# Graph attention over 8,192 nodes: a reordered opening, one matmul per own tile for both scores, and smaller, evenly spread chunks of statistics

**Trace summary.** The page is one execution under the profiler, slowest core; times in us unless marked ns, Lnnn a source line. Parts: engine busy times, 40 slices in busy tenths (PEclk is TensorE's granted clock), DMA queues, the critical chain, the costliest instruction groups (busy, mean ns, idle before and its releaser), DMA issues.

```text
span 147.3 us, 2863 instructions; the slowest of 8 cores (145.5 to 147.3 us)
## 1 busy us (share of the span) xinstructions
PE 133.5 (91%) x1119; PEld 128.5 (87%) x1119; DVE 109.7 (74%) x173; ACT 93.8 (64%) x130; POOL 87.7 (60%) x121
## 2 busy tenths in 40 slices
PE   4995987767994999999999999999999999999991
PEld 3783987757994999999999999999999999999980
DVE  0958797479938999979597798699779999310453
ACT  4287536859807992998099949949995990002221
POOL 3167867199799863999989962475096807400000
PEclk9999999999999699999999999999999999999998
DMA  5899999999999999999999999999999900000111
GB/s 164 175 277 326 358 318 355 325 349 319 360 325 343 345 333 327 350 343 340 296 298 311 332 345 336 340 338 338 340 334 347 323 22 4 7 0 0 53 40 53
DMA packets 6930, 38.63 MB, mean 262 GB/s; under 512 B 768, under 2 KB 1536, under 8 KB 2944
## 3 DMA queue, kind: packets, MB, share of 16 engines
q1 hardware_dynamic: 6768, 38.34, 79.1%
q10 hardware_dynamic: 144, 0.07, 0.2%
HBM read 37.88 MB, written 0.52 MB: 261 GB/s over the span
## 4 chain that ended last, share of the span: by engine, by line
PE 46%; POOL 14%; DMA 12%; ACT 8%; DVE 8%; issue 5%; SPq 4%; POOLq 0%; DVEq 0%; ACTq 0%
PE ps L841 44%; DMA raw<-adj_t 12%; ACT gate L480 5%; POOL products L332 4%; DVE weights L636 3%; ACT h L436 3%; DVE stats L559 3%; POOL scale L323 2%; POOL x_less_one L408 2%; POOL hsum L351 2%; SPq L192 2%; POOL sources L341 1%; DVE s L566 1%; PE ps L871 1%; PE ps L862 1%
## 5 line engine op out<-in xcount | busy, mean ns | idle before, releaser
L841 PE MATMUL ps<-sources,weights 128*128 128x129 f32 x1024 | 119.5, 278 | 8.3 <-DVE weights L636 6.2
L841 PEld LDWEIGHTS ps<-sources,weights 128*128 128x128 f32 x1024 | 117.3, 194 | 10.0 <-DVE weights L636 4.9
L636 DVE SCALAR_TENSOR_TENSOR weights<-ps,beta,gate 128x1024 f32<-128x1024 f32 x63 | 78.3, 1277 | 10.2 <-ACT gate L480 9.5
L480 ACT ACTIVATE gate<-raw 128x2048 uint8<-128x2048 int32 x31 | 57.9, 1896 | 5.2 <-DMA raw<-adj_t 5.2
L332 POOL TENSOR_TENSOR products<-h,w_a 128x1024 f32<-128x1024 f32 (+1 forms) x8 | 16.7, 2092 | 13.9 <-ACT h L436 13.8
L436 ACT ACTIVATE h<-xs,shift,scale 128x128 f32<-128x128 f32 x56 | 23.0, 480 | 0.0
L341 POOL TENSOR_TENSOR sources<-h,sources 128x512 f32<-128x512 f32 x14 | 14.4, 1048 | 4.5 <-ACT beta L443 4.3
L351 POOL TENSOR_TENSOR hsum<-hsum,h 128x1024 f32<-128x1024 f32 x7 | 16.6, 2366 | 0.1
L441 ACT ACTIVATE sources<-s,d_bias,d_scale 128x8 f32<-128x8 f32 (+2 forms) x9 | 3.6, 401 | 19.7 <-DVE s L566 19.7
L566 DVE TENSOR_REDUCE s<-products 128x8 f32<-128x1024 f32 (+1 forms) x8 | 8.6, 1081 | 6.1 <-POOL products L332 6.1
L559 DVE BATCH_NORM_STATS2 stats<-xs 128x6 f32<-128x128 f32 x60 | 13.2, 278 | 0.0
(11 more groups left out here) (88 smaller groups left out, 70.5 us busy)
## 6 DMA issues: line engine op xcount, KB each, us to landing
raw<-adj_t SPq DMA_DIRECT2D x31, 1024.0 KB, 12.2
xs<-x SPq DMA_DIRECT2D x7, 512.0 KB, 16.3
raw<-adj_t SPq DMA_DIRECT2D x2, 512.0 KB, 9.2
xs<-x SPq DMA_DIRECT2D x2, 256.0 KB, 3.0
out<-late SPq DMA_DIRECT2D x2, 128.0 KB, 1.7
out<-late SPq DMA_DIRECT2D x1, 192.0 KB, 1.9
wta<-w_ta ACTq DMA_DIRECT2D x1, 65.0 KB, 3.1
wf<-w SPq DMA_DIRECT2D x1, 64.0 KB, 12.7
```

The lines of the kernel that those rows point to most:

```text
L480: nc.scalar.activation(gate[:, u % GATE_SLOTS, :, :], raw[:, u % RAW_SLOTS, :, :], ACT.Sign)\
L636: nc.vector.scalar_tensor_tensor(weights[:, j % WT_SLOTS, :], rbc, beta[:, j:j + 1], gate[:, u % GATE_SLOTS, s, :], ALU.max, ALU.mult)\
L841: return nc.tensor.matmul(acc[g][:, t - first, :], weights[:, j % WT_SLOTS, t * P:(t + 1) * P], sources[:, j, :], start=j == 0 and t == fi ...
```

**Old kernel.**

| quantity | before |
|---|---|
| time, median of 3 runs | 149.07 us (148.46 to 149.76) |
| profiled execution: time, span of its slowest core | 149.08 us, 147.3 us |
| spans of the 8 cores | 145.5 to 147.3 us |
| busy share of the span: TensorE, VectorE, ScalarE, GpSimd | 91%, 74%, 64%, 60% |
| products with the sources (L841): busy, mean of one, number | 119.5 us, 278 ns, 1024 |
| idle time of TensorE before them | 8.3 us, of it 6.2 on the weights (L636) |
| first product, last product's end | 15.09 us, 142.62 us |
| DMA, mean over the span | 262 GB/s, 38.63 MB |

**Task.**

```python
h = jnp.maximum(_layernorm(x, axis=-1), 0.0)        # x: 8192 x 128
Wh = h @ W                                          # 128 x 128
s1, s2 = Wh @ a[:128, 0], Wh @ a[128:, 0]
e = leaky_relu(s1[:, None] + s2[None, :], 0.2)
attention = softmax(where(adj > 0, e, -9e15), axis=1)   # adj: 8192 x 8192, int32
x + elu(attention @ Wh)
```

**Modification.** TensorE computes both scores of an own tile with one matmul of two columns, and the scaled first scores are turned into rows by transposes, where before rows of first scores and rows of standard deviations were made and multiplied. VectorE forms the gates of the first source tile, and GpSimd does the moments of chunk 1 at that place. GpSimd also normalises the last half of chunk 1. Moments and scales are taken chunk by chunk, statistics are spread two tiles at a time, x is loaded further back among the units, ScalarE's list puts the rows of chunk 2 behind the gates of units 6 and 7, each unit is contiguous in memory, and the last stage by groups covers four source tiles in place of eight. The diff, cut to its core:

```diff
@@ -20,15 +20,15 @@
 FIRST_SOURCES = 2
-OWN_BY_DVE = 6
+OWN_BY_DVE = 4
 UNIT_TILES = 2
...
 H_SLOTS = 3
-BATCHES = [(1, 2), (2, 3), (3, 5), (5, 7), (7, 8)]
+BATCHES = [(n, n + 1) for n in range(1, 8)]
 GROUPS = [(0, 3), (3, 5), (5, 7), (7, 8)]
-WARM_FIRST, WARM_BEFORE, WARM_TURNED, WARM_BEHIND = 14, 4, 3, 4
+WARM_FIRST, WARM_BEFORE, WARM_TURNED, WARM_SCORES, WARM_BEHIND = 10, 7, 3, 1, 3
 MOST = max(last - first for first, last in GROUPS)
@@ -177,12 +174,18 @@
         x_chunks = x.rearrange("(n p t) f -> n p t f", p=P, t=TILES)
-        adj_units = adj_t.rearrange("(n p k s) i -> n k p s i", p=P, k=CHUNK_UNITS, s=UNIT_TILES)
+        adj_units = adj_t.rearrange("(u p s) i -> u p s i", p=P, s=UNIT_TILES)
+        adj_first = adj_t[0:UNIT_TILES * P, :].rearrange("(s p) i -> p s i", p=P)
         out_rows = out.rearrange("(p t) f -> p t f", t=TILES)
@@ -193,10 +196,10 @@
                 u, slot = g % UNITS, g % RAW_SLOTS
-                sp.dma_start(raw[:, slot, :, :], adj_units[u // CHUNK_UNITS, u % CHUNK_UNITS])\
+                sp.dma_start(raw[:, slot, :, :], adj_units[u] if u else adj_first)\
                     .then_inc(raw_in[slot], 16)
-            X_BEHIND = {1: 2, 3: 3, 5: 4, 6: 5, 9: 6, 12: 7}
+            X_BEHIND = {2: 2, 5: 3, 9: 4, 13: 5, 17: 6, 21: 7}
@@ -287,12 +290,6 @@
-            def gate_first():
-                pool.wait_ge(raw_first, 16)
-                for half in range(2):
-                    nc.gpsimd.tensor_scalar(half_of(gate[:, 0, 0, :], half), half_of(raw[:, 0, 0, :], half), 0.0, None,
-                                            ALU.is_gt).then_inc(first_gate, 1)
             def own_sources(tiles):
@@ -323,10 +320,25 @@
+            def normalise_last_half_of_first():
+                tiles = range(TILES + HALF, 2 * TILES)
+                to = h[:, 1, HALF:TILES, :]
+                for j in tiles:
+                    ins = nc.gpsimd.tensor_scalar(h[:, 1, j - TILES, :], xs[:, j, :], scale[:, j:j + 1], shift[:, j:j + 1],
+                                                  ALU.mult, ALU.add)
+                link(ins)
+                link(nc.gpsimd.tensor_scalar(to, to, 0.0, None, ALU.max))
+            def h_count(n):
+                return n * TILES - HALF
             def multiply_by_a2(n, tiles):
                 part = slice(*tiles)
-                pool.wait_ge(h_ready, (n - 1) * TILES + part.stop)
+                if n == 1 and part.start == 0:
+                    pool.wait_ge(h_ready, HALF)
                 if n >= 2:
+                    pool.wait_ge(h_ready, h_count(n))
                     pool.wait_ge(reduced, n)
@@ -377,44 +389,38 @@
             bounds_and_flag()
-            gate_first()
+            moments(0)
             pool.wait_ge(own_h, OWN_BY_DVE)
...
             own_sources((0, FIRST_SOURCES)).then_inc(first_sources, 1)
-            moments(0)
-            pool.wait_ge(d_ready, 2)
             own_sources((FIRST_SOURCES, HALF)).then_inc(sources_ready, 1)
             scale_and_shift(0)
+            pool.wait_ge(d_ready, 2)
             own_sources((HALF, TILES)).then_inc(sources_ready, 1)
+            normalise_last_half_of_first()
+            multiply_by_a2(1, (HALF, TILES))
+            multiply_by_a2(1, (0, HALF))
             moments(1)
-            multiply_by_a2(1, (0, HALF))
-            multiply_by_a2(1, (HALF, TILES))
+            scale_sources(1)
             scale_and_shift(1)
-            scale_sources(1)
             add_to_sum(0)
             add_to_sum(1)
-            moments(2)
-            multiply_by_a2(2, (0, TILES))
-            scale_and_shift(2)
-            add_to_sum(2)
-            scale_sources(2)
-            multiply_by_a2(3, (0, TILES))
-            moments(3)
-            scale_and_shift(3)
-            add_to_sum(3)
-            scale_sources(3)
-            nc.gpsimd.tensor_scalar(x_less_one[:, :, :], xs[:, 0:TILES, :], -1.0, None, ALU.add).then_inc(x_less_ready, 1)
-            multiply_by_a2(4, (0, TILES))
-            moments(4)
-            scale_and_shift(4)
-            add_to_sum(4)
-            scale_sources(4)
-            for n in range(5, CHUNKS):
+            for n in range(2, CHUNKS):
                 multiply_by_a2(n, (0, TILES))
-                add_to_sum(n)
-                scale_sources(n)
+                if n + 1 < CHUNKS:
+                    moments(n)
+                    scale_and_shift(n)
+                if n == 2:
+                    scale_sources(n)
+                    add_to_sum(n)
+                else:
+                    add_to_sum(n)
+                    scale_sources(n)
+                if n == 3:
+                    nc.gpsimd.tensor_scalar(x_less_one[:, :, :], xs[:, 0:TILES, :], -1.0, None, ALU.add)\
+                        .then_inc(x_less_ready, 1)
             fold_sum()
@@ -455,18 +461,18 @@
             nc.scalar.activation(bound[:, :], squares[:, :], ACT.Sqrt, scale=float(F)).then_inc(bound_ready, 1)
-            act.wait_ge(var_ready, 1)
-            nc.scalar.activation(scale[:, 0:TILES], var[:, :], ACT.Sqrt, scale=1.0 / F).then_inc(std_ready, 1)
+            act.wait_ge(own_mean_ready, 1)
             for t in range(OWN_BY_DVE, TILES):
...
                     .then_inc(own_h_last, 1)
+            act.wait_ge(var_ready, 1)
+            nc.scalar.activation(scale[:, 0:TILES], var[:, :], ACT.Sqrt, scale=1.0 / F).then_inc(std_ready, 1)
+            act.wait_ge(own_turn_done, 2)
+            nc.scalar.copy(half_of(own_turned, 1), own_turned_ps[:, 1, :]).then_inc(own_last_turned, 1)
             nc.scalar.activation(table_loads[:, 1:2], ones[:, 0:1], ACT.Exp)
-            for half in range(2):
-                act.wait_ge(root_turned, half + 1)
-                nc.scalar.copy(half_of(root_rows, half), root_rows_ps[:, half, :]).then_inc(root_rows_ready, 1)
             act.wait_ge(lift_ready, 1)
-            act.wait_ge(own_s2, 1)
-            d_and_beta((0, FIRST_SOURCES))
+            act.wait_ge(own_scores_ready, 1)
+            d_and_beta((0, HALF))
@@ -480,26 +486,49 @@
+                def form_gate(u, s):
+                    act.wait_ge(raw_in[u], 16)
+                    nc.scalar.activation(gate[:, u, s, :], raw[:, u, s, :], ACT.Sign).then_inc(gate_ready, 1)
                 for half in range(2):
-                    act.wait_ge(z_ready, half + 1)
-                    nc.scalar.activation(half_of(rbc, half), half_of(z_rows, half), ACT.Exp, bias=beta_bias[:, 0:1],
+                    act.wait_ge(s1_rows_done, half + 1)
+                    nc.scalar.activation(half_of(rbc, half), half_of(rbc, half), ACT.Exp, bias=beta_bias[:, 0:1],
                                          scale=SLOPE - 1.0).then_inc(r_ready, 1)
-                act.wait_ge(raw_in[0], 16)
-                nc.scalar.activation(gate[:, 0, 1, :], raw[:, 0, 1, :], ACT.Sign).then_inc(gate_ready, 1)
-                act.wait_ge(own_s2, 3)
-                d_and_beta((FIRST_SOURCES, TILES))
-                form_gates(1)
+                form_gate(0, 1)
+                form_gate(1, 0)
+                form_gate(1, 1)
+                act.wait_ge(own_scores_ready, 2)
+                d_and_beta((HALF, TILES))
                 form_gates(2)
...
                 form_gates(3)
-                normalise(1, 1)
+                form_gates(4)
                 source_factors(1)
-                for n in range(1, CHUNKS):
+                form_gates(5)
+                form_gates(6)
+                normalise(2, 0)
+                form_gates(7)
+                normalise(2, 1)
+                form_gates(8)
+                source_factors(2)
+                form_gates(9)
+                normalise(3, 0)
+                form_gates(10)
+                normalise(3, 1)
+                form_gates(11)
+                form_gates(12)
+                source_factors(3)
+                normalise(4, 0)
+                form_gates(13)
+                normalise(4, 1)
+                form_gates(14)
+                form_gates(15)
+                source_factors(4)
+                normalise(5, 0)
+                for n in range(4, CHUNKS):
                     for k in range(CHUNK_UNITS):
                         form_gates(n * CHUNK_UNITS + k)
-                        if n == 1 and k < 2:
-                            normalise(2, k)
-                        if n >= 2 and k == 0 and n + 1 < CHUNKS:
+                        if k == 0 and n + 1 < CHUNKS:
                             normalise(n + 1, 1)
@@ -582,52 +610,55 @@
...
+            nc.vector.tensor_copy(half_of(own_turned, 0), own_turned_ps[:, 0, :]).then_inc(own_first_turned, 1)
             dve.wait_ge(std_ready, 1)
             nc.vector.reciprocal(scale[:, own], scale[:, own]).then_inc(own_scale, 1)
+            def own_scores(half):
+                part = slice(half * HALF, (half + 1) * HALF)
+                dve.wait_ge(own_scores_done, half + 1)
+                nc.vector.tensor_tensor(own_and_s2[:, :, part], own_scores_ps[half],
```

(193 more changed lines are left out.)

10 lines of the change are left out of this document (5 added, 5 removed).

**Predicted.** TensorE was taken to bound the kernel from tile 13 on, so tile 13's start moves the end. 149.07 + 1.1 (later tile 13) + 0.3 (clock) + 0.3 (last stage) gave about 150.8 us, range 147.0 to 153.2.

**Outcome.** Run time went up by 2.2%.

The changed kernel took 152.19 us (median of 4; 152.08 to 153.10) beside 149.22 us for the kernel before: ratio 1.0216, 95% interval 1.0156 to 1.0277, so it is slower by about 3 us; whether by more than 2% is not settled.

A forecast was written before the change was run, and what follows sets the result against it.

The forecast's parts named there:

- slower by over 1%: Whole kernel: time more than 1% above the kernel before; chance 0.46, against 0.36 within 1% and 0.18 faster by over 1%.
- a later tile 13: TensorE's start of tile 13: chunk 2's rows behind two gates put its weights near 47.2 us, 1.1 us later.
- the clock: TensorE around tile 13: longer idle time before it may lengthen the stretch at granted clock 0.67, adding 0.3 us.
- the last stage: Last stage by groups: a last chunk of four tiles leaves half the cover for turns between groups, adding 0.3 us.
- What bounds: TensorE from tile 13 on: its products bound the kernel, so only when tile 13 starts can move the end.
- the premise: TensorE behind tile 13: from 46.14 us no wait on the weights costs it more than fractions of microseconds.
- the base: Before the change: tile 13's products begin at 46.14 us, after 1.98 us of TensorE idle time.
- The opening is swallowed by the wait at tile 13: Start of the kernel: the later first multiply and all gains there vanish in the wait at tile 13; no size added.
- the first multiply would come later: Opening: GpSimd's moments before its first sources and VectorE's statistics before its own scores delay it; no size given.

**Why the prediction was right on the side and missed the sizes.**

The changed kernel took 152.19 us beside 149.22. The forecast was 150.8 us, with slower by over 1% as the likeliest outcome. It forecast 1.7 us more, as a sum of three terms (a later tile 13, the clock, the last stage); 3.0 us were measured.

**Main cause.** Two losses of similar size.

First, ScalarE forms the normalised rows of chunk 2 behind the gates of units 6 and 7. The products, second scores and weights that tile 13 needs follow these rows, so on one core TensorE began tile 13 at 46.38 us instead of 44.40, after 4.79 us of idle time. Moving those rows one place earlier in the changed kernel, and nothing else, brought it from a ratio of 1.0216 to 1.0058 (1.0028 to 1.0087).

Second, the last stage, in which TensorE goes by groups of destination tiles, covers four source tiles in place of eight, so the products behind a group's end no longer cover its division, turn and projection. From the mean added to the first group to the last product, that core took 140.82 - 127.39 = 13.43 us before, of it 96 product instructions of 0.112 us (10.75 us), so 2.7 us of other work; after, 144.92 - 134.92 = 10.00 us with 48 (5.38 us), so 4.6 us: 1.9 us more. That part put alone into the kernel before made it 1.0148 times as long (1.0059 to 1.0237). Yet taking it out of the changed kernel gave nothing back (153.62 us, ratio 1.0300): the rest of the change has made the last weights late, and a stage of eight tiles then waits for them as long, 2.0 us, as the stage of four costs.

**What bounds: tile 13, by a chain from ScalarE's rows over GpSimd's products and VectorE's reduction.** Right. Earlier rows moved every link of the chain, and tile 13 by 2.2 us on that core. One part of the premise was not so: before the change TensorE did wait for weights behind tile 13, 0.49 us before tile 14 and 0.81 us before tile 28 on six of the eight cores. The forecast read the core that shows neither wait.

**Tile 13 would start 1.1 us later, with VectorE's weights for it done near 47.2 us.** The sign was right, the size partly luck. The gate of unit 7 was expected from 38.4 us and began at 37.95. But 38.4 and a gate of 1.90 and rows of 1.64 us make 41.9, not the 42.3 that the forecast went on from, so its own figures give 0.7 us; the rows ended at 41.40. Also, what every core waited for was unit 6, 2.15 to 2.62 us; only one waited for unit 7. And the base was read from the slowest core, which began tile 13 at 46.14 us, six of the other seven at 44.4 to 44.8. After the change the cores began at 45.6 to 46.6: 0.2 us earlier on the core of the base, 0.4 later on one, 1.1 to 2.0 later on six.

**The clock: 0.3 us more.** About right as a net cost, and luck. In itself the low clock costs far more: with idle matmuls put into the wait before tile 13, one core kept full clock and another, starting tile 13 within 0.1 us of it, ran the next 704 product instructions at first at 0.58: 78.88 against 80.53 us, 1.65 us for the clock. But before the change every core lost 2.1 us between tile 13 and the product of the sum of rows: those with a low clock mostly to the clock, those that kept full clock to weights that were late (1.3 us of it stands in the trace as the two waits before tiles 14 and 28). Two cores, one granted 0.69 in 46 to 50 us and one 1.00, both began tile 28 at 73.3 us. The changed kernel has no such wait behind tile 13, so there the low clock counts in full, 1.45 to 2.85 us, and the difference to the kernel before is 0.3 us at the median core. The forecast didn't have these two large amounts that nearly cancel. By the Trainium skill's page "TensorE: Matmul & The Clock Gate", section "The HAM clock gate", the array has an idle level of 1.2 GHz and a busy one of 2.4 GHz; the trace agrees, as 0.50 in 46 to 50 us behind 4.79 us of idle time is 1.2 GHz.

**The shorter last stage: 0.3 us.** This is the term that was mis-sized: 1.9 us, by the timelines before and after, and about 2.2 us by the time of the kernel before with that part alone. Three turns wait 0.49, 0.28 and 0.17 us for the division. The other 1.0 us is no single wait: the instructions behind a group no longer start while the products ahead of them are ending. The first projections started 0.17 us before the modelled end of the products ahead, and after the change 0.12 us behind it, and the six of them took 0.94 us in place of 0.83. The forecast gave no reason for 0.3 beyond half the cover.

**The opening is swallowed by the wait at tile 13.** Right. With GpSimd's first sources put ahead of its moments in the changed kernel, the first product began 2.8 us earlier on one core and tile 13 at 46.35 against 46.38 us, on most cores later, and the time was no better (ratio 1.0286). That the first multiply would come later didn't show: the median of the eight cores was 16.0 us before and after.

**What the forecast didn't see.** The short last stage is bound to the rest of the change. With eight tiles again, VectorE's last weights came 4.9 us later than in the kernel before and TensorE only 2.6 us later, and an eight-tile stage wants all of them in its first destination tile. Taking the rows of chunk 2 earlier and the reduction of the second scores one tile earlier as well gave 1.0102, with the same waits: the lead stayed 2.3 us short. Why was not settled.

The sum that the traces give for one core: 2.2 us up to the stage (134.92 - 127.39 us, less 48 products of 0.112 us), of it 2.0 the later tile 13 and 0.2 the clock net of what was lost before; 1.9 us in the stage; together 4.1 us at the last product (140.82 to 144.92). The medians differ by 3.0 us, less, because the slowest core before had a span 1.8 us longer than this core's (147.3 and 145.5 us), and after only 0.4 us (150.1 and 149.7 us).

**What to carry over.**

Before a start or a wait is read as a base, it is read on several cores: the page's slowest core can be late by more than the change moves. Where a last stage overlaps one group's end with the next group's products, its length has two limits: the cover behind each group must exceed the whole chain of division, turn, copy and projection, and the stage can't begin before the weights of all its source tiles are there. An order in one engine's list that delays the producer of a later reduction costs the idle time and then the clock after it; what the clock adds to the time is only what other waits in the same stretch didn't take before.

**What the runs showed of the hardware.**

TensorE's clock after the wait before tile 13, on the 64 cores of the eight profiled executions, read in 42 to 54 us: all nine cores that idled 1.75 us or less kept a granted clock of 1.00. Of the 25 that idled 1.96 to 2.65 us, 12 kept it and 13 fell. All 30 that idled 2.76 us or more fell, seven of the changed kernel's eight to 0.50 in 46 to 50 us and one to 0.61. 0.50 is the lower of the clock's two levels, 1.2 GHz. So the same idle time of 1.98 us left the clock up on one core and down on another.

With all eight cores in dense fp32 products, the granted clock in 75 to 120 us was 1.00 on each of them, before the change and after (core 4 after the change):

```profile
75.00:120.00 45.00, 45.00 (x405) 45.00 (x404) 36.67 (x44) 34.27 (x40) 32.32 (x38) 1.00 0.95 313
```

The Trainium skill's page "TensorE: Matmul & The Clock Gate", section "Seeing it yourself", speaks of a current limiter that takes a die to 13/16 of the clock once three of its cores run dense matmuls. Here all eight cores ran about 405 products in these 45 us at 1.00, so for this kernel the measurement decides.
